# Two-layer gated attention on eight cores: the way to the first score reordered, and the cross attention's weight products moved between the passes

## The chip, the cores and the metric

One Trainium2 chip, eight cores, one launch. Every core runs the same program on its own copy of the inputs (its own 128 of the 1024 rows stand first) and writes 128 rows of the output; the cores don't talk to each other. The metric is the device time in microseconds of the slowest core, as the median of the runs. Engines: TensorE (PE, with its weight loads PEld), VectorE (DVE), ScalarE (ACT), GpSimd (POOL), and SyncE (SP), which issues the DMAs.

## The reference, cut to what matters

The first of four stages is slot attention: the 1024 rows of x, normalized, are slots; 6404 context rows give keys and values.

```
Pn = rmsnorm(P, input_norm_w); k_proj = Pn @ Wk.T; v_proj = Pn @ Wv.T
for _ in range(3):
    sn = rmsnorm(slots, slot_norm_w)
    q_proj = sn @ Wq.T
    scores = einsum('bkd,bmd->bkm', q_proj, k_proj) * SCALE
    attn = softmax(scores, axis=-2)                      # over the slots
    attn = attn / (sum(attn, axis=-1) + EPS)
    updates = einsum('bkm,bmd->bkd', attn, v_proj)
    slots = gru_cell(updates, slots, wih, whh, bih, bhh)
```

Behind it come a top-8 mixture of 64 experts, a cross attention with 16 heads over the same context (its `Wq`, `Wkv`, `Wo` enter the kernel as products per head, `Wq Wk^T` and `Wv Wo`), and a second mixture of 8 experts. Each is added to x with a tanh gate.

## The kernel before

The context is 51 tiles of 128 rows (`UT = 51`). Slot attention makes three passes (`it` 0 to 2) over them. A step j of a pass has, on PE, six score matmuls (`scores(j + 3)`, each 128x512, in fp16 high and low parts: `slot_qh`, `slot_ql` against `ctx_rms_t_hi`, `ctx_rms_t_lo`), and the values (`values(j)`, three groups of 128x129 matmuls into banks 4 to 6). DVE takes the maximum (L1109), ACT the exp (L974) and the high part of the scaled context row (`slot_vh`, L980), DVE its low part (`slot_vl`), POOL the low part of the exps (`slot_exps_lo`, L1080). `LEAD = 3` scores stand ahead of the values. Score banks are two pairs in passes 0 and 1, three in pass 2. Pass 2 (`own`) needs the updates of the core's own 128 slots alone, so its values are 3 matmuls a step, and the work of ACT for a row (exp, row copy) takes about as long as that of PE.

Between the passes stands a GRU over the new slots (gates on PE, sigmoid and tanh on ACT, the rest on DVE and POOL) and the making of the new queries (`SlotQueries`: `products`, `mean_squares`, `roots`, `scale`, `highs`, `lows`). Where PE would be idle, `keep_awake` (L61) issues matmuls of zeros.

`Opening` is the way to the first score, written out by hand for each engine (`load`, `gpsimd`, `vector`, `tensor`, `scalar`): load x, the context in chunks (`CHUNKS`), and `slot_w` (nine 128x128 blocks); statistics of x, its normalized and scaled rows `xr` (named `ctx_ln_rows` in the trace, since they lie there), their transpose, the product of the query and key weights (`slot_wqk`) and the queries `slot_qh`, `slot_ql`; and for the context statistics per row tile (`stats`, L458), factors per chunk (`squares`, `roots`, `scales`), scaled rows (`scaled_rows`, some on POOL: `POOL_ROWS`), transposes by groups of four tiles (`turn`), and their high and low parts (`high`, `low`). What isn't needed for the first score is done in the steps of pass 0, after the tables `STATS`, `SQUARES`, `ROOTS`, `SCALES`, `TURNS`, `LN_SCALES`, `SLOTS`.

`Joins` makes the cross attention's weight products: `total` and `const` (a constant row of the output), and four rounds of `product`, sixteen heads in all, each round copied out of two banks by ACT or DVE. All of it stands at the end of pass 2. The four weight tensors lie in the last quarter of `w0`, the first experts' weights, so that the DMA of that quarter (L754) waits for the products. In pass 2 and the passes before, the rows of the context's layer norm for the cross attention are transposed, one per step or per six steps (`LN_TURNS`, `turn_ln`), and copied by ACT in pass 2 (L960). Semaphores alone order the engines; each engine issues in program order.

## Time and profile before

| | us |
|---|---|
| median of 3 runs (832.19 to 832.25) | 832.24 |
| profiled execution | 832.17 |
| its span on core 3, the slowest | 830.5 |
| spans of the cores, shortest to longest | 825.9 to 830.5 |
| opening, to the first exp (core 3) | 27.9 |
| pass 0, to the last values | to 175 |
| pass 1 | first exp at 194.7 |
| pass 2 | first exp at 357.8, block ends at 446.6 |

The device time is the span and 1.7 us around it. PE is busy 803.9 us of the span, DVE 558.3, POOL 490.0, ACT 475.4. A time in the timeline counts from the core's first instruction. "[1.74 <- ACT ... L960]" behind a row says that the engine was idle for 1.74 us before it, and whose end released it. A matmul of two halves in fp32 shows as two instructions.

### The profile page before, as it was taken

The page shows a single profiled execution, that of the slowest core. Times are in us where ns is not written, and L with a number is a line of the kernel's source. Part 1 is how long each engine was busy: PE and PEld are TensorE (multiplying, and loading weights), DVE is VectorE, ACT ScalarE, POOL GpSimd, SP SyncE. Part 2 cuts the span into 40 slices and gives each one's busy share as a digit, 9 for nine tenths or more (in the row PEclk, how much of TensorE's full clock was granted, in tenths as well). Part 3 has the DMA queues.
Part 4 walks back from the last instruction along what each step waited for, and adds up shares of the span by engine and source line. Part 5 has one row for each costly group of instructions (what it writes and reads, how often), then busy time and mean ns, then how long its engine had stood idle before and what let it go on. Part 6 is the DMA issues. An engine that isn't in the chain of part 4 may idle for free. (4 is left out here: it accounts for less than half of the span.)

```text
span 830.5 us, 16776 instructions; the slowest of 8 cores (825.9 to 830.5 us)
## 1 busy us (share of the span) xinstructions
PE 803.9 (97%) x6157; PEld 489.2 (59%) x6157; DVE 558.3 (67%) x1215; ACT 475.4 (57%) x975; POOL 490.0 (59%) x603
## 2 busy tenths in 40 slices
PE   6899999999999999999999999999999999999998
PEld 3577677755777777445555766555444444444458
DVE  4889887767888888599984487783764466421133
ACT  3577777666666666689986645335334433444441
POOL 2788888835988888257860056445445555555630
PEclk8999999999999999999999999999999999999999
DMA  8800000000000000000005600000000000000000
GB/s 209 219 3 2 2 2 1 2 1 1 2 2 2 2 2 2 2 0 2 1 2 178 229 1 2 1 1 1 2 0 1 1 1 0 1 1 1 0 1 4
DMA packets 11410, 18.38 MB, mean 22 GB/s; under 512 B 960, under 2 KB 10688, under 8 KB 10816
## 3 DMA queue, kind: packets, MB, share of 16 engines
q1 hardware_dynamic: 11328, 17.32, 7.0%
q8 instruction: 48, 0.79, 0.4%
q14 instruction: 34, 0.28, 0.1%
HBM read 17.25 MB, written 0.07 MB: 21 GB/s over the span
## 5 line engine op out<-in xcount | busy, mean ns | idle before, releaser
L1776 POOL TENSOR_TENSOR x_exps_lo<-x_exps 128x512 f16<-128x512 f32 (+2 forms) x204 | 171.0, 841 | 180.5 <-ACT x_exps L1760 140.8
L1760 ACT ACTIVATE x_exps<-ps 128x512 f32<-128x512 f32 (+2 forms) x255 | 130.2, 512 | 181.3 <-PE ps L1690 180.9
L1080 POOL TENSOR_TENSOR slot_exps_lo<-slot_exps 128x1024 f16<-128x1024 f32 (+1 forms) x102 | 189.0, 1854 | 43.9 <-ACT slot_exps L974 43.2
L1109 DVE TENSOR_REDUCE slot_mx<-ps 128x1 f32<-128x1024 f32 x153 | 186.3, 1218 | 16.0 <-PE ps L791 13.2
L974 ACT ACTIVATE slot_exps<-ps,slot_nb 128x1024 f32<-128x1024 f32 x153 | 168.9, 1104 | 12.5 <-DVE slot_nb L1112 11.2
L1798 DVE TENSOR_REDUCE run_max<-ps 128x1 f32<-128x512 f32 (+1 forms) x208 | 130.2, 664 | 51.3 <-PE ps L1663 48.7
L789 PE MATMUL ps<-slot_qh,ctx_rms_t_hi 128*128 128x512 f16 x302 | 114.7, 380 | 5.1 <-ACT slot_exps L974 3.4
L980 ACT ACTIVATE slot_vh<-ctx_rows,slot_rec 128x129 f16<-128x129 f32 x153 | 61.7, 404 | 92.7 <-DVE slot_rec L1120 92.7
L790 PE MATMUL ps<-slot_ql,ctx_rms_t_hi 128*128 128x512 f16 x302 | 114.5, 379 | 0.0
L791 PE MATMUL ps<-slot_qh,ctx_rms_t_lo 128*128 128x512 f16 x302 | 114.5, 379 | 0.0
L1789 DVE TENSOR_TENSOR x_exps_lo<-x_exps 128x512 f16<-128x512 f32 (+1 forms) x51 | 33.3, 652 | 83.9 <-PE ps L1702 73.0
L1699 PE MATMUL ps<-x_exps,ctx_ln_rows 128*128 128x512 bf16 (+2 forms) x255 | 87.5, 343 | 0.0
L1700 PE MATMUL ps<-x_exps,ctx_ln_rows 128*128 128x512 bf16 (+2 forms) x255 | 87.1, 341 | 0.0
L1690 PE MATMUL ps<-q_shifted_hi,ctx_ln_t 128*128 128x512 f16 (+2 forms) x255 | 85.7, 336 | 0.0
L1702 PE MATMUL ps<-x_exps_lo,ctx_ln_rows 128*128 128x512 f16 (+2 forms) x255 | 85.3, 334 | 0.2 <-POOL x_exps_lo L1776 0.2
L1689 PE MATMUL ps<-q_shifted_lo,ctx_ln_t 128*128 128x512 f16 (+2 forms) x255 | 85.5, 336 | 0.0
L1688 PE MATMUL ps<-q_shifted_hi,ctx_ln_t 128*128 128x512 f16 (+2 forms) x255 | 85.3, 335 | 0.1
L1133 DVE SCALAR_TENSOR_TENSOR slot_vl<-ctx_rows,slot_rec,slot_vh 128x129 f16<-128x129 f32 x102 | 64.7, 635 | 26.7 <-ACT slot_vh L980 25.0
L819 PE MATMUL ps<-slot_vl,slot_exps 128*128 128x129 f16 x851 | 73.3, 221 | 1.4 <-DVE slot_vl L1133 1.3
L826 PE MATMUL ps<-slot_vh,slot_exps_lo 128*128 128x129 f16 x851 | 73.2, 221 | 1.1 <-POOL slot_exps_lo L1080 1.1
L812 PE MATMUL ps<-slot_vh,slot_exps 128*128 128x129 f16 x851 | 73.1, 221 | 0.0
L1663 PE MATMUL ps<-ctx_ln_t,q_hi 128*128 128x512 f16 (+1 forms) x208 | 69.3, 372 | 1.2 <-DVE run_max L1798 0.7
(262 smaller groups left out, 1200.8 us busy)
## 6 DMA issues: line engine op xcount, KB each, us to landing
ffn_w<-in_ffn_w SPq DMA_DIRECT2D x1, 6144.0 KB, 25.7
ffn_w<-in_ffn_w SPq DMA_DIRECT2D x1, 2176.0 KB, 13.6
ffn_w<-in_ffn_w SPq DMA_DIRECT2D x1, 2048.0 KB, 9.4
ctx_rows<-in_ctx SPq DMA_DIRECT2D x1, 1024.0 KB, 11.2
ctx_rows<-in_ctx SPq DMA_DIRECT2D x1, 896.0 KB, 10.8
ctx_rows<-in_ctx SPq DMA_DIRECT2D x1, 768.0 KB, 7.1
slot_w<-in_slot_w SPq DMA_DIRECT2D x1, 576.0 KB, 9.4
x_rows<-in_x SPq DMA_DIRECT2D x1, 512.0 KB, 7.4
```

The source lines that it names most:

```text
L789: pe.matmul(o, k.pth[:, tile(j)], qh[:, half(h)], start=True, stop=False)
L790: pe.matmul(o, k.pth[:, tile(j)], ql[:, half(h)], start=False, stop=False)
L791: ins = pe.matmul(o, k.ptl[:, tile(j)], qh[:, half(h)], start=False, stop=True)
L974: act.activation(e[:, j % R, :].rearrange("p (h n) -> p h n", h=2), ps[:, b:b + 2, :], ACT.Exp, bias=nb[:, j % R, :], accum_out=sums[:, j ...
L1080: pool.tensor_tensor(el[:, q, at], e[:, q, at], top(e[:, q, at]), ALU.subtract).then_inc(el_ready, 1)
L1109: m_chain(dve.tensor_reduce(mx[:, q, :], ps[:, b:b + 2, :], AX.XY, ALU.max))
L1690: pe.matmul(o, k.n_t[:, j, 1, :], qh[:, b, w], start=False, stop=True).then_inc(s_ready, 1)
L1699: pe.matmul(o, k.n_rows[:, j, 0, :], eh, start=j == 0, stop=False)
L1700: pe.matmul(o, k.n_rows[:, j, 1, :], eh, start=False, stop=False)
L1760: act.activation(e[:, u % R, 0:w], ps[:, u % NSB, 0:w], ACT.Exp).then_inc(exp_done, 1)
L1776: pool.tensor_tensor(el[:, q, 0:w], e[:, q, 0:w], top(e[:, q, 0:w]), ALU.subtract).then_inc(pool_low, 1)
L1798: dve.tensor_reduce(runmax[:, h, g:g + 1], ps[:, bank(use), 0:keys], AX.X, ALU.max).then_inc(side_free, 1)
```

## The change

Four things, in one kernel.

1. The loads: x in two parts (the core's own tile, then seven tiles in another order of rows, 3584 bytes a partition), the first third of `slot_w` next, then the context, in five chunks instead of four; the rest of `slot_w` last.
2. The opening's order on each engine. PE: the slot weights' transposes and product ahead of xr's. DVE: four statistics instead of twelve ahead of `slot_ql`; the rest move into the steps (steps 0 to 7 have three each, before steps 0 to 5). ACT and POOL take over copies, squares and a scale; the second group of context rows is turned between the first and second score; the product for `slot_wvi` moves to step 46.
3. `Joins`: products 0 and 1 behind the gates of pass 0, `total` ahead of pass 1 and `const` behind its third score, products 2 and 3 behind the gates of pass 1. Zero matmuls there are fewer. The three zero matmuls that open the accumulators come behind the first three scores.
4. Pass 2: a layer norm row every 5 steps and not every 6; three zero matmuls behind each of the last values.

PE in the opening, in program order, as a difference (minus is before). `slot_exps` with `slot_wqk` is the product that gives the queries, `ident,ctx_rows` are the turns of the context.

```order
 L61 MATMUL ps<-zero_h 128x512 x24
-L536 MATMUL ps<-ident,ctx_ln_rows 128x128 x8
-L539 MATMUL ps<-ident,slot_w 128x128
-L540 MATMUL ps<-ident,slot_w 128x128
-L542 MATMUL ps<-slot_w,slot_wqv_t 128x128
+L552 MATMUL ps<-ident,slot_w 128x128
+L553 MATMUL ps<-ident,slot_w 128x128
+L61 MATMUL ps<-zero_h 128x512 x5
+L556 MATMUL ps<-slot_w,slot_wqv_t 128x128
+L61 MATMUL ps<-zero_h 128x512 x4
+L562 MATMUL ps<-ident,ctx_ln_rows 128x128 x8
+L566 MATMUL ps<-slot_exps,slot_wqk 128x512
```

The weights' transposes and product now stand in front of the transposes of xr, with nine zeros between.

DVE between win_scaled and the first maximum, before:

```order
L479 TENSOR_SCALAR ctx_rms_v<-ctx_root_recips 128x8
L458 BN_STATS ctx_stats<-ctx_rows 128x6 x2
L461 BN_AGGR ctx_mv<-ctx_stats 128x2 x2
L445 TENSOR_SCALAR slot_exps<-ps 128x512
L458 BN_STATS ctx_stats<-ctx_rows 128x6 x10
L461 BN_AGGR ctx_mv<-ctx_stats 128x2 x10
L467 TENSOR_TENSOR ctx_msq<-ctx_mv 128x12
L468 TENSOR_SCALAR ctx_msq<-ctx_mv 128x12
L469 SCALAR_TENSOR_TENSOR ctx_msq<-ctx_msq,ctx_mv 128x12
L451 SCALAR_TENSOR_TENSOR slot_ql<-ps,win_scaled,slot_qh 128x512 x2
L508 SCALAR_TENSOR_TENSOR ctx_rms_t_lo<-ps,ctx_rms_t_hi 128x512
```

and now:

```order
L460 TENSOR_SCALAR slot_exps<-ps 128x512 [waits xr_turned]
L498 TENSOR_SCALAR ctx_rms_v<-ctx_root_recips 128x8 [waits c_roots]
L460 TENSOR_SCALAR slot_exps<-ps 128x512 [waits xr_turned]
L477 BN_STATS ctx_stats<-ctx_rows 128x6 [waits ld_ctx1]
L477 BN_STATS ctx_stats<-ctx_rows 128x6 x3
L480 BN_AGGR ctx_mv<-ctx_stats 128x2 [waits c_stats] x4
L468 SCALAR_TENSOR_TENSOR slot_ql<-ps,win_scaled,slot_qh 128x512 [waits pro_q_high,win_ready]
L527 SCALAR_TENSOR_TENSOR ctx_rms_t_lo<-ps,ctx_rms_t_hi 128x512 [waits c_pth]
L468 SCALAR_TENSOR_TENSOR slot_ql<-ps,win_scaled,slot_qh 128x512 [waits pro_q_high]
```

Eight statistics and the squares are gone from in front of slot_ql, a second copy of xr has come, and the low part of the first context group stands between the two halves of slot_ql.

PE at the seam from pass 0 to pass 1, behind the last gates, now (before: L61 x10, then L243, L247 x2, L243, L842 x9, and the scores):

```order
L61 MATMUL ps<-zero_h 128x512 x3
L189 MATMUL ps<-ffn_w 128x128 x16
L244 MATMUL ps<-slots_t,slot_wqk 128x512
L248 MATMUL ps<-slot_exps,mean_w 128x512 x2
L244 MATMUL ps<-slots_t,slot_wqk 128x512
L170 MATMUL ps<-ffn_w 128x128 x8
L807 MATMUL ps<-slot_qh,ctx_rms_t_hi 128x512
```

Sixteen matmuls of the weight products (`ffn_w` is where the weights lie) replace seven zeros, and `total` replaces the nine.

The diff, cut to its core:

```diff
-    BANKS = ((1, 3), (5, 7), (1, 3), (5, 7))
-    SUM_BANK, CONST_BANK = 5, 7
+    BANKS = ((6, 7), (4, 5), (6, 7), (4, 5))
+    SUM_BANK, CONST_BANK = 7, 7
...
-CHUNKS = [(0, 8), (8, 20), (20, 36), (36, UT)]
+CHUNKS = [(0, 8), (8, 12), (12, 20), (20, 36), (36, UT)]
...
+    HEAD_STATS = 14
+    STATS = {**{n: (14 + 3 * n, min(17 + 3 * n, 36)) for n in range(8)}, **{8 + n: (36 + n, 37 + n) for n in range(UT - 36)}}
+    SQUARES, ROOTS, SCALES = {1: 2, 7: 3, 22: 4}, {2: 2, 8: 3, 23: 4}, {2: 2, 8: 3, 23: 4}
+    LN_SCALES = {1: 0, 3: 1, 5: 2, 10: 3, 25: 4}
+    SMALL_STEP = 4
...
-    POOL_ROWS = (1, 3, 6, 8, 9, 10, 11)
+    POOL_ROWS = (1, 3, 5, 7, 9, 11)
+    WVI_STEP = 46
...
-        sp.dma_start(k.x[:, :, :], a["x"].rearrange("(i p) d -> p i d", p=P)).then_inc(k.ld_x, 16)
+        sp.dma_start(k.x[:, 0, :], a["x"][0:P, :]).then_inc(k.ld_x, 16)
+        sp.dma_start(k.x[:, 1:TT, :], a["x"][P:T, :].rearrange("(p i) d -> p i d", i=TT - 1)).then_inc(k.ld_x, 16)
+        sp.dma_start(k.slot_w[:, 0:3 * D], a["slot_w"][:, 0:3 * D]).then_inc(k.ld_slot_w, 16)
...
+        sp.dma_start(k.slot_w[:, 3 * D:9 * D], a["slot_w"][:, 3 * D:9 * D]).then_inc(self.w_rest, 16)
...
-        for c in range(2):
-            pool.wait_ge(self.scaled, c + 1)
-            for j in self.POOL_ROWS:
-                if self.chunk_of(j) == c:
-                    pool.tensor_scalar(k.rows[:, j, 0:D], k.rows[:, j, 0:D], self.rms_v[:, j:j + 1], 1.0,
-                                       ALU.mult, ALU.mult).then_inc(self.rows_pool, 1)
-            if c == 0:
-                for i in range(TT):
-                    pool.tensor_scalar(self.xn[:, i, :], k.x[:, i, :], self.x_sc[:, 0, i:i + 1], self.x_sc[:, 1, i:i + 1],
-                                       ALU.mult, ALU.add).then_inc(self.xn_ready, 1)
+        pool.wait_ge(self.scaled, 1)
+        self.rows_beside(pool, 0)
+        self.squares_beside(pool, 1)
+        self.slot_rows(pool, range(0, 2))
+        self.scales(pool, chain, 1)
+        pool.wait_ge(self.scaled, 2)
+        self.rows_beside(pool, 1)
+        self.slot_rows(pool, range(2, TT))
...
-        self.scales(dve, chain, 0)
+        for h in range(2):
+            dve.wait_ge(self.xr_turned, h + 1)
+            dve.tensor_scalar(q.t[0][:, half(h)], k.ps[:, self.XR_BANK + h, :], 1.0, None, ALU.mult).then_inc(self.xr_copied, 1)
+            if h == 0:
+                self.scales(dve, chain, 0)
         dve.wait_ge(k.ld_ctx[1], 16)
-        self.stats(dve, 8, 10)
-        dve.wait_ge(self.xr_turned, 2)
-        dve.tensor_scalar(q.t[0][:, half(1)], k.ps[:, self.XR_BANK + 1, :], 1.0, None, ALU.mult).then_inc(self.xr_last, 1)
-        self.stats(dve, 10, 20)
-        self.squares(dve, 1)
+        self.stats(dve, 8, 12)
         dve.wait_ge(self.win_ready, 1)
         for h in range(2):
             dve.wait_ge(self.q_high, h + 1)
             dve.scalar_tensor_tensor(out=q.ql[:, half(h)], in0=k.ps[:, self.Q_BANK + h, :], scalar=k.win_s[:, :],
                                      in1=q.qh[:, half(h)], op0=ALU.mult, op1=ALU.subtract).then_inc(q.low, 1)
-        self.low(dve, 0)
-        self.scales(dve, chain, 1)
+            if h == 0:
+                self.low(dve, 0)
+        dve.wait_ge(k.ld_ctx[2], 16)
+        self.stats(dve, 12, self.HEAD_STATS)
...
+        elif j == self.WVI_STEP:
+            pe.wait_ge(self.w_rest, 16)
+            pe.matmul(self.k.ps[:, self.BANK, 0:3 * D], self.wqv_t[:, D:2 * D], self.k.slot_w[:, 3 * D:6 * D], start=True, stop=True).then_inc(self.w_ps, 1)
...
-        self.high(act, 0)
+            if h == 0:
+                self.high(act, 0)
+        self.scaled_rows(act, (4, 6))
         self.roots(act, 1)
+        act.wait_ge(self.scaled, 2)
+        self.scaled_rows(act, (8, 10))
         self.high(act, 1)
-        act.wait_ge(self.w_ps, 2)
-        act.activation(k.wvi[:, :], ps[:, self.W_BANK, 0:3 * D], ACT.Copy, scale=k.cols[:, C_WIN:C_WIN + 1]).then_inc(self.w_copied, 1)
...
+        if j == self.WVI_STEP + 3:
+            act.wait_ge(self.w_ps, 2)
+            act.activation(self.k.wvi[:, :], self.k.ps[:, self.BANK, 0:3 * D], ACT.Copy, scale=self.k.cols[:, C_WIN:C_WIN + 1]).then_inc(self.w_copied, 1)
...
-                {3 + 6 * n: LN_COUNT[0] + LN_COUNT[1] + n for n in range(LN_COUNT[2])})
+                {3 + 5 * n: LN_COUNT[0] + LN_COUNT[1] + n for n in range(LN_COUNT[2])})
...
+                    pe.wait_ge(joins.copied[2 * it - 2], 2)
+                    if it == 1:
+                        joins.total(pe)
+                    else:
+                        keep_awake(k, pe, Joins.SUM_BANK, AWAKE)
...
                 for j in range(LEAD):
                     scores(j)
+                    if not it and j == 0:
+                        opening.turn(pe, 1)
                 if not it:
 
-                    pe.wait_ge(opening.xr_copied, 1)
-                    pe.wait_ge(opening.xr_last, 1)
-                    pe.wait_ge(opening.w_copied, 2)
-                    zero_sums()
+                    pe.wait_ge(opening.xr_copied, 2)
+                    pe.wait_ge(opening.w_copied, 1)
+                else:
+                    pe.wait_ge(joins.copied[2 * it - 1], 2)
+                zero_sums()
+                if it == 1:
+                    joins.const(pe)
                 if own:
                     for j in range(UT + 1):
                         if j + LEAD < UT:
                             scores(j + LEAD)
                         if j >= 1:
                             early_gates(j - 1)
-                            if j == UT - 2:
-                                pe.wait_ge(exp_done, n0 + UT - 1)
-                                joins.product(pe, 0)
                             values(j - 1)
                         turn_ln(ln_turn(it, j))
-                        if j == UT - 5 or j == UT - 4:
+                        if j >= UT - 3:
 
                             pe.wait_ge(nt_done, UT)
-                            keep_awake(k, pe, ln_bank(it), 1)
-                        elif j == UT - 3:
-                            joins.total(pe)
-                        elif j == UT - 2:
-                            keep_awake(k, pe, GR, 2)
-                        elif j == UT - 1:
-                            pe.wait_ge(exp_done, n0 + UT)
-                            joins.const(pe)
-                            keep_awake(k, pe, GR, 2)
-                    pe.wait_ge(joins.const_copied, 1)
-                    joins.product(pe, 1)
-                    joins.product(pe, 2)
+                            keep_awake(k, pe, ln_bank(it), 3 if j < UT else AWAKE_LAST)
...
                 if own:
-                    joins.product(pe, 3)
-
-                pe.wait_ge(z_ready, gates_before(it) + 1)
-                keep_awake(k, pe, GZ, AWAKE_OWN if own else AWAKE_GATES)
+                    keep_awake(k, pe, GZ, AWAKE_OWN)
+                else:
+
+                    keep_awake(k, pe, GZ, 3)
+                    pe.wait_ge(nz_ready, gates_before(it) + 1)
+                    joins.product(pe, 2 * it)
+                    pe.wait_ge(rh_ready, gates_before(it) + 2)
+                    joins.product(pe, 2 * it + 1)
...
+                    for odd in range(2):
+                        joins.act_copy(act, 2 * it - 1, odd)
...
-            for odd in range(2):
-                joins.act_copy(act, 3, odd)
...
+                    for odd in range(2):
+                        joins.dve_copy(dve, 2 * it - 2, odd)
...
+                if it == 1:
+                    joins.dve_sum(dve)
...
+                    elif j == 0:
+                        joins.dve_const(dve)
```

## Rows read from the trace of the kernel before

**Rows 1.** The cores: span and mean granted TensorE clock of two of the eight.
```profile
core 0: 827.1 us, clock 0.996
...
core 3: 830.5 us, clock 0.996
```

**Rows 2.** Stages of core 3: busy us (count) of PE, PEld, DVE, ACT, POOL; PEclk, DMA.
```profile
10.00:20.00 10.00, 5.35 (x18) 3.34 (x19) 5.48 (x39) 5.75 (x19) 3.10 (x8) 0.66 0.93 241
...
100.00:200.00 100.00, 97.16 (x920) 65.32 (x917) 74.25 (x142) 67.66 (x141) 68.26 (x67) 1.00 0.01 2
```

**Rows 3.** The timeline of core 3's opening: start, duration, engine, line, operation, [idle before].
```profile
1.30 0.56 SPq L354 DMA_DIRECT2D ctx_rows<-in_ctx  x1
...
8.20 1.65 DVE L422 BATCH_NORM_STATS2 n_stats<-x_rows 128x6 f32<-128x128 f32 x8 [6.72 <-DMA x_rows<-in_x]
...
12.54 0.16 DVE L436 TENSOR_TENSOR n_rms_scale<-n_scale,n_rms_scale 128x8 f32<-128x8 f32 x1
...
13.83 1.97 PE L536 MATMUL ps<-ident,ctx_ln_rows 128*128 128x128 f32 x8 [5.50 <-POOL ctx_ln_rows L375]
...
14.50 0.14 DVE L440 TENSOR_SCALAR win_scaled<-cols_sb 128x1 f32<-128x1 f32 x1
...
18.42 1.02 PE L546 MATMUL ps<-slot_exps,slot_wqk 128*128 128x512 f32 x2
...
19.65 2.02 DVE L458 BATCH_NORM_STATS2 ctx_stats<-ctx_rows 128x6 f32<-128x128 f32 x10
...
19.70 3.45 POOL L385 TENSOR_SCALAR ctx_ln_rows<-x_rows,n_scale 128x128 f32<-128x128 f32 x8
...
20.07 0.66 ACT L611 ACTIVATE slot_qh<-ps,win_scaled 128x512 f16<-128x512 f32 x1
...
21.62 0.81 PE L551 MATMUL ps<-slot_w,slot_wqv_t 128*128 128x384 f32 x2
...
22.90 1.40 DVE L451 SCALAR_TENSOR_TENSOR slot_ql<-ps,win_scaled,slot_qh 128x512 f16<-128x512 f32 x2
...
24.95 0.39 PE L789 MATMUL ps<-slot_qh,ctx_rms_t_hi 128*128 128x512 f16 x1 [1.66 <-DVE ctx_rms_t_lo L508]
...
27.91 1.11 ACT L974 ACTIVATE slot_exps<-ps,slot_nb 128x1024 f32<-128x1024 f32 x1 [3.35 <-DVE slot_nb L1112]
```

**Rows 4.** The timeline of core 0, the same first statistics.
```profile
4.68 1.65 DVE L422 BATCH_NORM_STATS2 n_stats<-x_rows 128x6 f32<-128x128 f32 x8 [3.19 <-DMA x_rows<-in_x]
```

**Rows 5.** DMA issues, one of them: tile, queue, count, KB, us to landing.
```profile
ctx_rows<-in_ctx SPq DMA_DIRECT2D x1, 512.0 KB, 8.5
```

**Rows 6.** The timeline of core 3 from pass 0 to pass 1.
```profile
183.76 0.70 DVE L1203 TENSOR_TENSOR ps<-ps,slot_exps_lo 128x512 f32<-128x512 f32 x1
...
183.77 2.32 PE L61 MATMUL ps<-zero_h 128*128 128x512 f16 x10
...
187.98 0.69 ACT L262 ACTIVATE slot_exps<-ps,eps_1e 128x512 f32<-128x512 f32 x1
...
189.77 2.11 PE L842 MATMUL ps<-zero_h 128*128 128x512 f16 x9
...
194.68 1.11 ACT L974 ACTIVATE slot_exps<-ps,slot_nb 128x1024 f32<-128x1024 f32 x1 [2.66 <-DVE slot_nb L1112]
```

**Rows 7.** The timeline of core 3 at the end of pass 2.
```profile
431.96 0.39 PE L61 MATMUL ps<-zero_h 128*128 128x512 f16 x1 [1.74 <-ACT ctx_ln_t L960]
...
435.13 1.12 ACT L974 ACTIVATE slot_exps<-ps,slot_nb 128x1024 f32<-128x1024 f32 x1 [1.83 <-DVE slot_nb L1112]
...
436.74 0.70 DVE L1147 SCALAR_TENSOR_TENSOR slot_vl<-ctx_rows,slot_rec,slot_vh 128x129 f16<-128x129 f32 x2 [0.20 <-ACT slot_vh L980]
...
439.27 2.06 PE L188 MATMUL ps<-ffn_w 64*128 64x128 f32 x32
...
441.25 0.33 PE L925 MATMUL ps<-ident,slot_exps 128*128 128x128 f32 x1
...
443.91 1.47 PE L61 MATMUL ps<-zero_h 128*128 128x512 f16 x6
...
445.27 1.08 ACT L202 ACTIVATE wqk_heads<-ps 128x512 f32<-128x512 f32 x2
```

94 lines of the change are left out of this document (45 added, 49 removed).

## The prediction

> **What bounds the kernel now.** I read the page first, then the cores, then stages, and the timeline only where the stages show gaps. All eight cores do the same work without talking to each other and the slowest sets the time: core 3 takes 830.5 us, core 0 827.1 [rows 1]. In a stage inside the passes TensorE (PE) is busy 97% of the time at the full clock, ahead of every other engine [rows 2]. So what TensorE has to issue there costs its full price, and what it does not issue there is gained. The stretch from 10 to 20 us is different: PE is busy 5.35 us of 10 and its granted clock averages 0.66 [rows 2]. There, and between and behind the passes, a chain of small steps sets the time. The change works on these places alone: the opening, the two seams between the passes, the end of pass 2.
>
> The opening of core 3 [rows 3]: x lands, and the DVE statistics start at 8.20; the factors of x are ready at 12.70; the transposes of the normalized x begin at 13.83, after 5.50 us in which PE had nothing, and go at half clock (1.97 us for eight). The products with wqk follow from 18.42. Then the chain passes to DVE: ten BN_STATS (2.02 us from 19.65) with their aggregates and squares stand in its queue ahead of slot_ql, which comes only at 22.90; ctx_rms_t_lo follows, and the first score starts at 24.95, the first exp at 27.91. From there PE is full. On core 0 x lands at 4.68 instead of 8.20 [rows 4], 3.5 us sooner, and this is about the 3.4 us by which its span is shorter [rows 1]: what the opening gains or loses reaches the end one to one.
>
> **The opening, step by step (core 3).** I keep x at 8.20 and walk the new order with the durations of [rows 3]. The factors stay at 12.70: W's transposes and wqv_t now run in the gap of 5.50 us, and the extra ScalarE (ACT) copy of 256 columns stands where ACT waited. ACT's four rows of xr get the wqk copy between them, so xr is complete near 14.8, and the first half is transposed by 14.4 at full clock (half of 1.97, halved again). DVE is free at 14.64, after win_scaled, and copies the first half (0.66, as ACT's slot_qh of the same size): 15.3. The first product with wqk (1.02) ends at 16.35. slot_qh of half 0 (0.66) ends at 17.05. PE meanwhile turns group 0 (four transposes at full clock, 0.5, and 0.1 of wait) and then runs the second product: 18.05; slot_qh of half 1 ends at 18.75. DVE has done only four statistics (about 1.15 with aggregates) and the second copy by 17.5, then slot_ql of half 0 (0.70), ctx_rms_t_lo (0.7), and slot_ql of half 1, which now waits for ACT and ends at 19.6. So the second half of the first score, which began at 24.95 + 3 x 0.22 = 25.60, begins at 19.65: **5.95 us earlier**. Bounds: 6.3 if ACT's small steps overlap better; 4.5 if the chain that now fills ACT and POOL before the first exp (context tiles 4 and 6, roots, a scale by POOL, tiles 8 and 10, ctx_rms_t_hi of group 1) ends late. In my walk it ends at 21.85 and the first exp is due at 21.9, so that cover is thin.
>
> What it costs later. (1) The product for wvi (128x384, 0.81 us, behind the turns today, when PE has nothing to do) moves to step 46 of pass 0, where PE is full; the last 0.17 of the row overlaps what follows, so **+0.65**. Its ACT copy falls before the last exp, and PE works on gates then: nothing. (2) DVE has six more statistics inside the loop, so steps 6 and 7 carry three each as steps 0 to 5 do; POOL has six slot rows (3.45 us for eight) between its last turn work and its first slot_exps_lo, and the squares of two chunks; ACT waits in step 3 for a scale from POOL. PE runs full today with three statistics in a step, so I charge **+0.5** (0 to 1.5). (3) turn(1) moves between the first two scores, in front of the wait for the first exp (2.96 us from the first score): nothing. If that cover were gone it costs 0.5.
>
> The x load is now two transfers and a third of slot_w goes ahead of the context. Why x lands at 8.20 on one core and 4.68 on another [rows 3, 4] the trace does not say, so this has bounds from both sides: nothing, if the late engine is late whatever the pieces, and 1.5 us of gain, if x lands on core 3 as on core 0: the factors stand behind four statistics of the context's first chunk, which lands 8.5 us after its issue at 1.30 [rows 3, 5], at 9.8, and the two together then end at 11.2 instead of 12.70. On the other side one more issue of 0.56 us [rows 3] delays most of x by half a us. I take 0, the row of core 3 itself. The Trainium skill ("DMA: Bandwidth & Descriptors", Bandwidth, Measured) advises batching into transfers of at least 1 MiB and calls those under 64 KB dominated by descriptors. By that the split of 512 KB into 64 and 448 should hurt. The rows show no price for size, since the same 512 KB took 3.5 us longer on one core than on the other. By the page the sum would be worse by some tenths, by the rows it is open.
>
> **Seam from pass 0 to pass 1.** Today PE fills it with ten zero matmuls from 183.77 and nine from 189.77, 0.22 us each [rows 6]. Now: three zeros (0.65), then products 0 and 1, sixteen matmuls. The same sixteen took 1.98 us from 439.27 to the next start at 441.25 [rows 7]. They wait for DVE's first less_z, which ends at 184.46 [rows 6], so the first product of the queries starts at 186.4 and not 185.93 (the end of ten zeros). The first Ln of the mean squares (187.98) follows one to one, **+0.4**, and everything to the first exp at 194.68 with it. total() takes about the time of the nine zeros it replaces. The copies: DVE's two lie in its wait for the roots, ACT's two (1.08 for two such [rows 7]) in its wait of 2.66 before the first exp [rows 6]. Without that cover they would cost 1.1. Behind the third score stand now three zeros that were ahead of the pass (0.65) and const() (0.25), and DVE must copy o_const before the first slot_vl, on which PE's second group of values waits (about 0.5 more). PE is full there: 1.4, less some 0.7 that PE stands still today in the first steps for POOL and DVE, **+0.7**. Bounds for the seam: 0.4 to 2.0. **Seam from pass 1 to 2**: the same +0.4 (0.2 to 1.0); one zero matmul more costs nothing, since ACT's exp and row copies take as long as PE there.
>
> **End of pass 2** [rows 7]. Three things go. (a) PE stands 1.74 us at 431.96 for ACT's last copy of a transposed context row, with the last score queued behind it; the last exp then waits 1.83 us and starts at 435.13. With a row every 5 steps and not 6, the last one is done at step 38, and the exp starts at 433.3. (b) total, const and three products with two forced waits stand between the last values. Today the last low row is ready at 437.44, 2.31 after the exp's start, so it is 435.6 then. The values of row 49 go at 435.3, three zeros and a gate (0.65 + 0.2) come behind, and the last values end near 436.35 and not 439.27. (c) Products 1 and 2 (1.98) hold the transpose of the updates to 441.25. Now six zeros (1.3) do: 437.65. That is **-3.6** (2.6 to 3.9). In the gates product 3 goes from PE, so the six zeros from 443.91 start 0.9 earlier and no longer hold the last transpose, and ACT's last two copies (1.08 to 446.35), the last thing before the block's end, are gone; DVE and the table load end it near 445.2 on today's scale: **-1.15** (0.6 to 1.3). The DMA of the rest of w0 goes out 90 us earlier, and nothing waits for it then or now.
>
> **The sum.** -5.95 + 0.65 + 0.5 + 0.4 + 0.7 + 0.4 - 3.6 - 1.15 = -8.05 us. The profiled execution took 832.17 us (span 830.5), the median of the runs is 832.24, the same within 0.1. Forecast **824.1 us**.
>
> **The rivals.**
> - *x lands early on the late cores* as well. For it: core 3 is late by 3.5 us for the same bytes, and 128 long rows replace 896 short ones. Against: nothing shows that the count of pieces is the cause. 1.5 less: 822.6. Chance 0.22.
> - *The first steps pay back.* POOL and ACT get the work that DVE had before the first score; if their chain is late before the first exp and again in steps 1 to 3, the opening gives 1.0 less and the steps cost 1.5 and not 0.5: 2.0 more, 826.1. For it: the margin of 0.05 us in my walk. Against: in that opening ACT and POOL stand idle much of the time today. Chance 0.18.
> - *Slower:* the same stretch at half clock in both seams and at the end of pass 2, since zeros are replaced there by products that wait. Three times 3.4 is 10.2, more than the 8.05, so 834.3. It decides from the third stretch on. Against it: the waits there are below 2 us, not 5.5 [rows 3, 7]. Chance 0.02.
> - *No change:* the late core keeps its end because something past the passes (a load) sets it. Against: the span followed x one to one. Chance 0.02.
>
> **How the numbers follow.** The forecast case has 0.50, with its own range of 822.9 to 825.3. The range of 820.9 to 827.6 takes in early x with the seams at their low bounds and, above, the first steps' payback with the seams near 2; about 0.04 lies below and 0.1 above. A measurement of this kernel tells 0.2% (1.7 us) from no change. Faster by more: 0.96; within: 0.02; slower: 0.02.
>
> **What the changed profile would show.** First exp on core 3 near 22 if x lands at 8.2; full clock from 10 to 20 us; ctx statistics no longer ahead of slot_ql. The first exp of pass 1 about 0.4 later after the last gate than now. No wait of PE on the row copy near the end of pass 2, the last exp 1.8 us sooner behind the one before it, no product between the last values and the transpose of the updates. I am wrong if PE shows gaps after the first exp, if the seams lose more than 2 us together, or if the late cores' x moves by more than 1.5 us.

## The result, and the profile after

The changed kernel takes **822.62 us** (median of 4 runs, 822.24 to 822.72), the kernel before beside it 832.25 (832.19 to 832.62): a ratio of 0.9882, 95% interval 0.9866 to 0.9898, 9.6 us less. Forecast were 824.1 with a range of 820.9 to 827.6. The time is the one given for the rival of an early x, 822.6, but the parts below show another make-up. In five of the experiments TensorE's granted clock stood at 0.81 for 160 us behind the passes on some or all cores; their times are not comparable with the others and they are read by their stages ahead of it.

The cores [rows 1], and two stages of core 3 [rows 2], in the changed kernel:

```profile
core 0: 820.6 us, clock 1.000
...
core 3: 819.6 us, clock 1.000
core 4: 820.9 us, clock 1.000
```

```profile
10.00:20.00 10.00, 8.33 (x39) 3.78 (x37) 9.07 (x40) 7.50 (x23) 7.12 (x21) 1.00 1.01 280
100.00:200.00 100.00, 97.97 (x942) 67.25 (x939) 73.50 (x147) 67.70 (x139) 67.11 (x60) 1.00 0.01 2
```

The cores now end within 1.3 us of each other, where it was 4.6, and the clock from 10 to 20 us is 1.00 instead of 0.66. The opening of core 3 [rows 3] in the changed kernel, by the timeline:

```profile
6.23 1.65 DVE L439 BATCH_NORM_STATS2 n_stats<-x_rows 128x6 f32<-128x128 f32 x8 [4.75 <-DMA x_rows<-in_x]
...
10.57 0.15 DVE L453 TENSOR_TENSOR n_rms_scale<-n_scale,n_rms_scale 128x8 f32<-128x8 f32 x1
...
11.85 0.63 PE L562 MATMUL ps<-ident,ctx_ln_rows 128*128 128x128 f32 x4 [1.06 <-POOL ctx_ln_rows L382]
...
13.41 1.10 PE L566 MATMUL ps<-slot_exps,slot_wqk 128*128 128x512 f32 x2
...
16.82 0.39 PE L819 MATMUL ps<-slot_qh,ctx_rms_t_hi 128*128 128x512 f16 x1 [0.31 <-DVE ctx_rms_t_lo L527]
...
19.78 1.11 ACT L1003 ACTIVATE slot_exps<-ps,slot_nb 128x1024 f32<-128x1024 f32 x1 [0.41 <-DVE slot_nb L1137]
```

And of core 4, the slowest one now:

```profile
7.53 1.64 DVE L439 BATCH_NORM_STATS2 n_stats<-x_rows 128x6 f32<-128x128 f32 x8 [6.04 <-DMA x_rows<-in_x]
...
21.08 1.11 ACT L1003 ACTIVATE slot_exps<-ps,slot_nb 128x1024 f32<-128x1024 f32 x1 [0.41 <-DVE slot_nb L1137]
```

From x's first statistics to the first exp it is 13.55 us on both cores; before it was 19.71 on core 3. The first seam of core 3 [rows 6]:

```profile
176.80 0.81 PE L61 MATMUL ps<-zero_h 128*128 128x512 f16 x3
...
179.53 1.12 PE L244 MATMUL ps<-slots_t,slot_wqk 128*128 128x512 f32 x2
...
181.55 0.69 ACT L263 ACTIVATE slot_exps<-ps,eps_1e 128x512 f32<-128x512 f32 x1 [0.62 <-PE ps L248]
...
188.24 1.11 ACT L1003 ACTIVATE slot_exps<-ps,slot_nb 128x1024 f32<-128x1024 f32 x1 [1.50 <-DVE slot_nb L1137]
```

From the first zero matmul to the first Ln of the mean squares it is 4.75 us, before 4.21. The end of pass 2 of core 3 [rows 7]:

```profile
427.51 1.12 ACT L1003 ACTIVATE slot_exps<-ps,slot_nb 128x1024 f32<-128x1024 f32 x1
...
429.11 0.70 DVE L1174 SCALAR_TENSOR_TENSOR slot_vl<-ctx_rows,slot_rec,slot_vh 128x129 f16<-128x129 f32 x2 [0.20 <-ACT slot_vh L1009]
...
430.76 1.46 PE L61 MATMUL ps<-zero_h 128*128 128x512 f16 x6
432.06 0.27 PE L946 MATMUL ps<-ident,slot_exps 128*128 128x128 f32 x1
...
433.90 1.47 PE L61 MATMUL ps<-zero_h 128*128 128x512 f16 x6 [0.27 <-ACT slot_exps L1054]
```

The last exp no longer waits, and from it to the transpose of the updates it is 4.55 us, before 6.12.

The same exp (L974 before, L1003 after) can be looked up in both traces, and so the gain can be followed from stage to stage. Core 3 against core 3, in us, minus is sooner; in the stages from the fifth exp to the router all eight cores agree within 0.13, and behind the router they don't:

| stage | forecast | measured |
|---|---|---|
| x's first statistics | 0 | -1.97 (slowest core against slowest: -0.67) |
| from there to the first exp | -5.95 | -6.16 |
| to the fifth exp | +0.5 | +0.76 |
| fifth to the 46th exp | 0 | -0.06 |
| 46th exp to the zeros of the gates (wvi) | +0.65 | +0.46 |
| seam 1: to the first exp of pass 1 | +0.4 | +0.53 |
| its next seven exps | +0.7 | +0.70 |
| seam 2: to the first exp of pass 2 | +0.4 | +0.74 |
| pass 2 to its 50th exp | 0 | -0.69 |
| last exp | -1.83 | -1.93 |
| from it to the first product of the router | -2.92 | -2.60 |
| from there to the end | 0 | -0.68 (-0.28 to -0.90 by core) |

### The profile page after: what moved, and what is told of

Same layout as the page of the kernel before. It is cut to its first block and busy times, and to the rows that moved or that the text cites. A ratio compares the mean times of both kernels' runs of the same rounds, so it can differ in the third digit from the quotient of the medians.

```text
span 820.7 us, 16791 instructions; the slowest of 8 cores (819.6 to 820.9 us)
## 1 busy us (share of the span) xinstructions
PE 802.2 (98%) x6152; PEld 487.6 (59%) x6152; DVE 559.2 (68%) x1214; ACT 474.0 (58%) x976; POOL 493.0 (60%) x616
## 5 line engine op out<-in xcount | busy, mean ns | idle before, releaser
L1003 ACT ACTIVATE slot_exps<-ps,slot_nb 128x1024 f32<-128x1024 f32 x153 | 168.8, 1103 | 5.1 <-DVE slot_nb L1137 3.6
L842 PE MATMUL ps<-slot_vh,slot_exps 128*128 128x129 f16 x851 | 73.2, 221 | 0.1
```

What stands on the lines that cost most here:

```text
L1003: act.activation(e[:, j % R, :].rearrange("p (h n) -> p h n", h=2), ps[:, b:b + 2, :], ACT.Exp, bias=nb[:, j % R, :], accum_out=sums[:, j ...
```

## The experiments

**x in one transfer again.**

```diff
-        sp.dma_start(k.x[:, 0, :], a["x"][0:P, :]).then_inc(k.ld_x, 16)
-        sp.dma_start(k.x[:, 1:TT, :], a["x"][P:T, :].rearrange("(p i) d -> p i d", i=TT - 1)).then_inc(k.ld_x, 16)
+        sp.dma_start(k.x[:, :, :], a["x"].rearrange("(i p) d -> p i d", p=P)).then_inc(k.ld_x, 16)
...
```

> The kernel after the change, with x loaded by one transfer in rows of 512 bytes, as before the change. The prediction took 0 for the new form of this load; the ledger of the two traces has x's first statistics between 6.2 and 7.5 us on all cores now, where they were between 4.7 and 8.2. Theory A (the form of the load evens the cores out): the first statistics spread over some 3.5 us again, the latest core near 8.2, and the slowest core ends 0.7 us later, 823.3. Theory B (the landing has nothing to do with the form, and another load ahead or behind it, or chance, moved it): spread of 1.3 us as now, 822.6. Everything behind the first statistics should be as in the changed kernel within 0.3 us by both.

Ratio to the kernel before 1.0174 (1.0161 to 1.0188), with the clock at 0.81 behind 445 us on all cores of the profiled execution. In the opening, core 0's timeline and core 5's:

```profile
5.04 1.65 DVE L438 BATCH_NORM_STATS2 n_stats<-x_rows 128x6 f32<-128x128 f32 x8 [3.56 <-DMA x_rows<-in_x]
...
9.47 0.39 ACT L612 ACTIVATE slot_wqv_t<-ps 128x256 f32<-128x256 f32 x1 [1.60 <-PE ps L552]
```

```profile
7.79 1.65 DVE L438 BATCH_NORM_STATS2 n_stats<-x_rows 128x6 f32<-128x128 f32 x8 [6.30 <-DMA x_rows<-in_x]
```

The spread is 3.0 us again, so the form of the load evens the cores out (theory A), but the latest is at 7.8 and not 8.2. The slowest core's first exp comes at 21.33, in the changed kernel at 21.08. The early cores gain nothing. With x at 5.04 on core 0 the first exp still comes at 19.71, since ACT then stands 1.60 us for the transposes of slot_w (the second row), whose copy is in its queue ahead of the second root of x. PE comes to these transposes only at 9.05, with no idle time behind the 24 zero matmuls that open its queue: with x early, these zeros bound the opening.

**x in two transfers, the second in short rows.**

```diff
-a["x"][P:T, :].rearrange("(p i) d -> p i d", i=TT - 1)
+a["x"][P:T, :].rearrange("(i p) d -> p i d", p=P)
```

> The kernel after the change, with x in two transfers as now, but the second in 896 rows of 512 bytes instead of 128 rows of 3584. Theory A1 (long rows even the cores out): the spread of x's first statistics is near 3.5 us and the latest near 8.2 to 8.7 us (0.5 for the second issue), 823.3 to 823.8. Theory A2 (the split does it): as the changed kernel, 822.6, latest near 7.5.

No ratio: its executions lay between 826 and 922 us, and in all but one of them two or more cores had a mean clock of 0.964 or less. That one took 826.06, with its slowest core at 823.2, where the changed kernel's stood at 820.9. Core 5:

```profile
9.28 0.87 DVE L439 BATCH_NORM_STATS2 n_stats<-x_rows 128x6 f32<-128x128 f32 x4 [7.79 <-DMA x_rows<-in_x]
```

Spread 3.7, latest 9.28, slowest first exp 23.90, of which 1.07 is a granted clock at the lower level from 14.8 to 18.2 us on this core. So it is the long rows (theory A1); the split by itself costs, by this one trace. With short rows x's latest core is at 7.75 to 8.20 (one transfer, three traces) or 9.28 (two), with long rows at 6.92 to 7.71 (eight traces): the two ranges nearly touch, and their means are 0.6 apart. This is the place where the page "DMA: Bandwidth & Descriptors" of the Trainium skill (Bandwidth, Measured) spoke against the split, since it asks for transfers of at least 1 MiB and calls those under 64 KB dominated by descriptors. The traces agree with it for rows of 512 bytes, where two transfers landed later than one, and not for the long rows, where x in two transfers and in three, below, was there sooner.

**The opening without its nine zero matmuls.**

```diff
-        keep_awake(k, pe, self.Q_BANK, 5)
...
-        keep_awake(k, pe, self.Q_BANK, 4)
```

> The kernel after the change without the nine zero matmuls (five and four) in the gap of the opening; the products with slot_w stay there. Theory C (the zeros are what keeps the clock up): the granted clock falls from 1.00 to about 0.66 in the window 10 to 20 us as in the kernel before, the eight transposes of x take 1.97 us again and not 1.26, the products and turns behind them twice as long too; first exp about 2 us later, 824.6. Theory D (the products with slot_w in the gap and the shorter gap are enough): clock 1.00, first exp unchanged, 822.6.

Ratio 1.0199 (1.0181 to 1.0217), with the clock at 0.81 behind 445 us on all cores of the profiled execution, so it was run once more:

> The changed kernel without the nine zero matmuls in the gap of the opening, once more, for its time under a whole clock behind 445 us. Its first trace had the first exp 1.05 to 2.4 us later behind x's first statistics, with a granted clock of 0.83 between 10 and 20 us. Theory C (the zeros hold the clock up and that is worth about 2 us): 824.4. Theory D (nothing): 822.6.

825.97 us, ratio 0.9905 (0.9885 to 0.9924). Core 2, the window from 10 to 20 us, and its timeline:

```profile
10.00:20.00 10.00, 7.81 (x24) 4.17 (x24) 7.73 (x38) 6.33 (x19) 4.89 (x14) 0.66 1.01 256
```

```profile
12.37 1.97 PE L560 MATMUL ps<-ident,ctx_ln_rows 128*128 128x128 f32 x8 [1.98 <-POOL ctx_ln_rows L382]
14.33 2.04 PE L564 MATMUL ps<-slot_exps,slot_wqk 128*128 128x512 f32 x2
```

The transposes take 1.97 us and the first product 2.04 instead of 1.10: the lower of the two levels, which this core had from 11.1 us on, in the middle of an idle stretch of 1.98 us. The first exp comes 1.1 to 2.5 us later behind x, and the slowest core's router product at 441.91 instead of 440.25. Theory C holds: 1.7 us of the opening's gain are these zeros. The rest of the 3.4 us in the time is a clock of 0.81 in the last 12 to 15 us of one die: the slowest core without it, core 4, ends at 822.5, 1.6 later than the changed kernel's slowest. On this chip the kernel before took 833.69, 1.4 more than where the changed kernel was measured, and the two ratios, 0.9905 and 0.9882, are 1.9 us apart.

**The context rows of the last pass turned every 6 steps.**

```diff
-                {3 + 5 * n: LN_COUNT[0] + LN_COUNT[1] + n for n in range(LN_COUNT[2])})
+                {3 + 6 * n: LN_COUNT[0] + LN_COUNT[1] + n for n in range(LN_COUNT[2])})
```

> The kernel after the change with the context rows of the last pass turned every 6 steps again instead of every 5. In the two traces the last exp came 1.93 us sooner behind the one before it, and the exps of the last pass from the first to the 50th took 0.65 us less, which the prediction had not. Theory E (the pace of the turns gives both): both are lost, 822.6 + 1.93 + 0.65 = 825.2. Theory F (the wait for the last copy now stands at step 48 instead of 46, behind the last score, so the last exp is not held by the pace of 6; the pace gives the 0.65 alone): 823.2 plus what the wait at step 48 holds of the last values, at most 1.0. Theory G (neither: both came from the products taken out of the end): 822.6.

Ratio 1.0191 (1.0178 to 1.0205), again with the lower clock on all cores. Ahead of it nothing moves: pass 2 to its 50th exp +0.01 to +0.11, the last exp -0.02, the router's product 0.00. With the wait at step 48 the pace of the turns is worth nothing, and theory E falls. Whether it was the wait's place (F) or the products taken out (G) is open until the next:

**The same, with the wait where it was.**

```diff
-                        if j >= UT - 3:
+                        if j >= UT - 5:
```

> The changed kernel with turns every 6 steps in the last pass, and with TensorE's wait for the last copied row (with its zero matmuls) from step 46 on, as before the change, instead of step 48. The pace alone had cost nothing (+0.05 and -0.02 us). Theory L (the place of the wait held the last score): the last exp comes 1.9 us later again behind the one before it, router's product 1.9 later. Theory M (it was the products that stood there): unchanged within 0.2.

825.4 us, ratio 0.9914 (0.9898 to 0.993). Core 3 at the end of pass 2:

```profile
426.29 0.82 PE L61 MATMUL ps<-zero_h 128*128 128x512 f16 x3 [1.74 <-ACT ctx_ln_t L989]
...
429.89 1.11 ACT L1003 ACTIVATE slot_exps<-ps,slot_nb 128x1024 f32<-128x1024 f32 x1 [2.27 <-DVE slot_nb L1137]
```

The wait of 1.74 us is back, to the hundredth, and the last exp is 2.37 later on every core. Theory L: with a turn every 6 steps it is the place of the wait. Of the 2.37, 1.93 is what the change had gained. The other 0.43 is the edit's own: step 46 now issues three zero matmuls ahead of the last score (0.22 each), where the kernel before had one.

The pace of 5 with the old place of the wait was not run. The changed kernel's trace shows what it would do. Its last copy of a turned row, on core 3:

```profile
415.52 0.37 ACT L989 ACTIVATE ctx_ln_t<-ps 128x256 f16<-128x256 f32 x1
```

It ends at 415.89, and PE's step 46 comes past 424. So a wait at step 46 would find the row there. Either half of the edit takes the 1.93 away, the pace or the place, and my step (a) named one of the two.

**The changed kernel once more.** On another chip, as a control of the lower clock:

> The changed kernel itself, unaltered, on this chip. Four kernels that differ from it by a few lines took 846 to 849 us on one chip, with a granted clock of 0.81 between about 445 and 606 us on one or both dies, which costs 22.3 to 25.2 us of span, while the kernel before took 832 there and was not slowed. Theory H (it is the chip: the changed kernel and its variants run at 0.81 there alike): about 845. Theory I (each variant brings it by what it does differently): 822.6 again, clock 1.00.

822.55 us, ratio 0.9882 (0.9868 to 0.9896), clock 1.00 on all cores in all four executions, every stage within 0.1 of the first trace from the fifth exp on. Theory H could not be tried, since this chip was another one than that of the first four experiments.

**Each half alone.** The kernel before with only the moved products, their total and constant, and the new end of the last pass:

```diff
-    BANKS = ((1, 3), (5, 7), (1, 3), (5, 7))
-    SUM_BANK, CONST_BANK = 5, 7
+    BANKS = ((6, 7), (4, 5), (6, 7), (4, 5))
+    SUM_BANK, CONST_BANK = 7, 7
...
+                    joins.product(pe, 2 * it)
+                    pe.wait_ge(rh_ready, gates_before(it) + 2)
+                    joins.product(pe, 2 * it + 1)
...
```

> The kernel before with only the second half of the change: the weight products, their total and constant between the passes and the new end of the last pass; the opening as before, x in one transfer. By the ledger, on every core against the kernel before: first seam +0.54 to the first exp and +0.70 behind it, second seam +0.74, last pass -0.65 to its 50th exp, last exp -1.93, from there to the router's product -2.60: -3.2 in sum, so 829.0 if the clock is whole. Theory J (the stages don't depend on each other): each of these within 0.1. Rival K (some of these came from the new opening's shift of work in pass 0, the -0.65 above all): the last pass gives nothing, 829.7. If the fall of the clock at 445 us comes from these products' new place, it shows here and not in the kernel with the new opening only.

828.53 us, ratio 0.9954 (0.9941 to 0.9967). Seams +0.54, +0.70 and +0.54, last exp -1.93, to the router -2.60, the same on all cores. But pass 2 gives nothing (+0.12): rival K has the number. With only the new opening and the product for wvi in step 46:

```diff
...
+        elif j == self.WVI_STEP:
+            pe.wait_ge(self.w_rest, 16)
+            pe.matmul(self.k.ps[:, self.BANK, 0:3 * D], self.wqv_t[:, D:2 * D], self.k.slot_w[:, 3 * D:6 * D], start=True, stop=True).then_inc(self.w_ps, 1)
...
```

> The kernel before with only the first half of the change: the new opening, with x in two transfers, and the product for the values' weights in step 46 of the first pass. By the ledger: first exp 6.1 us sooner behind x's first statistics, +0.76 to the fifth exp, +0.45 from the 46th to the gates, so 832.2 - 0.7 (x's latest core) - 6.1 + 0.8 + 0.4 = 826.6 if the clock is whole. If the fall of the clock at 445 us comes from a fuller TensorE in the first 30 us or from cores that start in step, it shows here and not in the kernel with the moved products only.

828.32 us, ratio 0.995 (0.9936 to 0.9964): 1.7 more than worked out. The opening and pass 0 are as expected (-6.15, +0.77, +0.45), pass 2 to its 50th exp gives nothing here either (0.0), and the time is lost at the old end of pass 2. There core 0 has, in the windows and the timeline:

```profile
426.00:430.00 4.00, 4.00 (x20) 2.43 (x18) 1.82 (x5) 1.19 (x4) 0.05 (x1) 0.57 0.00 0
```

```profile
420.37 0.50 DVE L1149 TENSOR_TENSOR slot_exps_lo<-slot_exps 128x128 f16<-128x128 f32 x1
...
425.45 0.39 PE L61 MATMUL ps<-zero_h 128*128 128x512 f16 x1 [2.32 <-ACT ctx_ln_t L986]
...
428.98 2.22 PE L171 MATMUL ps<-ffn_w 128*128 128x128 f32 x16
```

and core 2, on which the clock stays whole:

```profile
426.00:430.00 4.00, 4.00 (x40) 3.29 (x40) 2.09 (x6) 2.17 (x7) 0.19 (x1) 1.00 0.02 4
```

PE stood 2.32 us there for the row copy on all eight cores, and between 0.3 us before the end of this wait and 1.1 us behind it the clock fell on six of them, which lose 1.5 to 1.7 us to the router's product; cores 2 and 6 lose none. The wait is 0.58 longer than the 1.74 of the kernel before, and a stall 5 us ahead of it is worth just that: the DVE instruction at 420.37 takes 0.50 instead of 0.27 on every core, and the exp behind it starts 2.18 after the one before instead of 1.60. In the kernel before the same stall stands in the middle of pass 2 (below), the wait is 1.74 and no core's clock falls there. That the longer wait brings the fall is likely by this, and not shown. So the halves sum to 3.9 + 4.1 = 8.0 us and the whole gives 9.85: each half alone still has the stall, and the new opening alone has the fall of the clock at a wait that the new end of the pass takes away.

**Product 3 behind the queries' products in the second seam**, and four zeros for six ahead of the transpose of the updates:

```diff
                     else:
-                        keep_awake(k, pe, Joins.SUM_BANK, AWAKE)
+                        joins.product(pe, 3)
...
-                    joins.product(pe, 2 * it + 1)
+                    if not it:
+                        joins.product(pe, 1)
...
-    AWAKE_OWN, AWAKE_LAST = 6, 6
+    AWAKE_OWN, AWAKE_LAST = 6, 4
```

> The changed kernel with product 3 moved in the second seam: behind the second product of the queries, in place of the nine zero matmuls, and not ahead of the first one. Also four zero matmuls instead of six ahead of the last pass's transpose of the updates. In the changed kernel the first product of the queries in this seam starts 0.85 us after its input (slots_t) is ready, since product 3 stands ahead of it, and the mean squares 0.7 us after theirs; and the nine zeros hold the first score by 0.37. Theory N (the second seam's +0.54 is TensorE's queue order): first exp of the last pass 0.7 us sooner behind the last gate, and 0.2 sooner at the transpose: 821.7. Rival O (the chain waits for another engine there as well, DVE's copies first): within 0.1 of the changed kernel, 822.5. Rival P (the clock falls without the zeros): 3.4 us at half clock beside full work, 824 or more.

823.08 us, ratio 0.9876 (0.9861 to 0.9892). The second seam of core 3 in the changed kernel:

```profile
342.12 2.06 PE L189 MATMUL ps<-ffn_w 64*128 64x128 f32 x32
342.57 0.68 DVE L1230 TENSOR_TENSOR slots_t<-ps,slot_exps 128x512 f32<-128x512 f32 x1
...
344.11 1.13 PE L244 MATMUL ps<-slots_t,slot_wqk 128*128 128x512 f32 x2
...
352.82 1.11 ACT L1003 ACTIVATE slot_exps<-ps,slot_nb 128x1024 f32<-128x1024 f32 x1 [1.68 <-DVE slot_nb L1137]
```

and with product 3 moved:

```profile
342.07 1.16 PE L189 MATMUL ps<-ffn_w 64*128 64x128 f32 x16
...
343.35 1.10 PE L244 MATMUL ps<-slots_t,slot_wqk 128*128 128x512 f32 x2
...
352.23 1.11 ACT L1004 ACTIVATE slot_exps<-ps,slot_nb 128x1024 f32<-128x1024 f32 x1 [1.68 <-DVE slot_nb L1138]
```

0.54 sooner on every core and 0.24 more at the end: the seam's price is the order of PE's queue (theory N), at 0.5 and not 0.7. The time doesn't show it (ratio 0.9876 against 0.9882, inside the intervals). The cores of one die end at 818.3 to 819.5, those of the other at 820.3 to 821.3, with a clock of 0.81 from 807 us on.

**x in three pieces**, with statistics and aggregates piece by piece:

```diff
-        dve.wait_ge(k.ld_x, 32)
-        for i in range(TT):
-            dve.bn_stats(self.x_st[:, i, :], k.x[:, i, :]).then_inc(self.x_stats, 1)
+        for lo, hi, loaded in ((0, 1, k.ld_x), (1, 4, self.ld_x2), (4, TT, self.ld_x3)):
+            dve.wait_ge(loaded, 16)
+            for i in range(lo, hi):
+                dve.bn_stats(self.x_st[:, i, :], k.x[:, i, :]).then_inc(self.x_stats, 1)
...
```

> The changed kernel with x in three transfers (64, 192 and 256 KB, in rows of 512, 1536 and 2048 bytes), each with its own semaphore, and the statistics and aggregates of each piece taken when it is there. Behind the last landing stand four statistics and four aggregates instead of eight and eight: 1.1 us less, less about 0.45 for one more issue on the queue, which also puts slot_w and the first context chunk off by 0.45. Theory Q (x's latest core sets the time): slowest core's first exp 0.6 us sooner than its 21.1, near 20.5, so 821.9. Rival R (on the early cores of the other runs the first exp did not come before 19.5 to 19.8 however early x was, so another load sets a floor, and it moves up by 0.45 here): the early cores near 20.1, the late ones near 20.5, 821.9 to 822.3. Rival S (short pieces land late, as with rows of 512 bytes): up to 824.

823.22 us, ratio 0.9878 (0.986 to 0.9897). Core 2, whose first exp is the latest:

```profile
3.23 0.29 DVE L442 BATCH_NORM_STATS2 n_stats<-x_rows 128x6 f32<-128x128 f32 x1 [1.74 <-DMA x_rows<-in_x]
...
4.67 0.68 DVE L442 BATCH_NORM_STATS2 n_stats<-x_rows 128x6 f32<-128x128 f32 x3 [0.93 <-DMA x_rows<-in_x]
...
6.06 0.88 DVE L442 BATCH_NORM_STATS2 n_stats<-x_rows 128x6 f32<-128x128 f32 x4 [0.50 <-DMA x_rows<-in_x]
...
9.38 0.27 PE L555 MATMUL ps<-ident,slot_w 128*128 128x128 f32 x1
...
9.80 0.38 ACT L616 ACTIVATE slot_wqv_t<-ps 128x256 f32<-128x256 f32 x1 [1.95 <-PE ps L556]
...
20.02 1.11 ACT L1006 ACTIVATE slot_exps<-ps,slot_nb 128x1024 f32<-128x1024 f32 x1 [0.42 <-DVE slot_nb L1140]
```

The slowest first exp is at 20.02 instead of 21.08, more than the 0.6 of theory Q. But x no longer sets it: ACT stands 0.5 to 1.95 us on all eight cores for the transposes of slot_w, which PE reaches with no idle time behind its 24 opening zeros, between 8.20 and 9.38, the later the later its clock rose (4.7 to 7.1 us). So there is a floor, as rival R has it, and on the cores with early x it is these zeros and not another load. Again the cores with a whole clock end at 818.8 to 819.8, and two (2 and 3) at 821.4 and 820.8 with 0.81 behind 808.

**Both.**

> The changed kernel with both edits that gained on undisturbed cores: product 3 behind the queries' products in the second seam and four zero matmuls at the end (0.54 and 0.24 us sooner on every core), and x in three transfers with the statistics taken piece by piece (slowest core's router product 0.9 to 1.1 us sooner, at 439.2 instead of 440.1 to 440.3). Theory T (the two are apart in time and add up): the slowest core's router product near 438.4, all cores between 437.4 and 438.5, and 822.6 - 0.8 - 1.0 = 820.8 where the clock stays whole to the end. Rival U (cores that reach the last layer closer together lose more clock in the last 15 us, where it stood at 0.81 on one die in the two traces of the single edits): the slowest die 1.6 to 2.0 us later, 822.6, no gain over the changed kernel.

843.07 us, ratio 1.0129 (1.0109 to 1.0149): slower than the kernel before. The windows behind the passes on core 3, and on core 1 of the same execution:

```profile
480.00:600.00 120.00, 120.00 (x752) 69.45 (x751) 75.95 (x129) 45.14 (x110) 56.86 (x90) 0.81 0.00 1
```

```profile
480.00:600.00 120.00, 118.92 (x800) 67.93 (x801) 84.09 (x145) 51.01 (x116) 64.21 (x92) 1.00 0.01 1
```

and its cores:

```profile
core 1: 819.5 us, clock 1.000
core 2: 841.0 us, clock 0.964
core 3: 841.2 us, clock 0.964
core 4: 840.9 us, clock 0.965
core 5: 841.2 us, clock 0.965
core 6: 819.5 us, clock 1.000
```

In the seam and at the end the two edits are both there (0.53 and 0.23), and up to the router the slowest core stands at 438.87, the changed kernel's at 440.25: theory T, 0.5 short of its 438.4, of which 0.3 is a slowest first exp at 20.30 and not 20.02. Cores with a whole clock end at 818.3 to 819.5. Rival U named a loss of clock, in another stretch (the last 15 us) and ten times smaller than the 22 us from 443 us on; its reason, cores closer together, is not shown. No version here beats the changed kernel clear of the noise.

## Why the prediction was right, and where it was wrong

- **The opening** was right in its mechanism and nearly in size: the chain from x to the first exp is 6.16 shorter (5.95), PE's clock is whole, and no context statistics beyond four stand ahead of slot_ql. The zeros in the gap carry 1.7 of it by the runs without them (1.1 to 2.5 by core).
- **"I take 0" for x** failed. The latest core's x comes 0.67 sooner (7.53 for 8.20), and the traces with long rows have it at 6.92 to 7.71. The rival of an early x had the sign and the cause (fewer, longer rows), but its mechanism is not what happened: late cores did not land like the early ones of before (4.7); early ones became later and late ones earlier. That its 822.6 is the measured time is chance, the sum of other terms.
- **The early steps** were +0.76 for +0.5, inside the bounds (step 6 takes three statistics, but step 7 one); between 20 and 60 us PE waits three times for slot_vl on core 3, 1.0 us in sum. **wvi** cost 0.45 and not 0.65, with and without the rest of the change.
- **Seam 1** was right: +0.53 and +0.70 for +0.4 and +0.7. **Seam 2** was +0.74 for +0.4; +0.54 is the queue order, shown by both the half with the products alone and the moved product 3. The other 0.2 appears only when both halves are in.
- **The end of pass 2** was right in sum (-4.53 for -4.75), and step (a) had half of the reason. What holds the last score is that PE waits for the last copy at step 46, ahead of it. "With a row every 5 steps and not 6" takes that wait away by the trace (the copy ends 8 us ahead of step 46). But the change also moves the wait to step 48, and with it there the row every 5 steps has no effect. I read the diff's new number as the cause and took the moved condition for cosmetic.
- **Pass 2 and the stretch behind the passes** were not in the sum at all: -0.69 and -0.68. Of the first, 0.58 sits at one place, where before one DVE instruction starts 0.22 late and takes 0.55 instead of 0.27:

```profile
390.81 0.55 DVE L1123 TENSOR_TENSOR slot_exps_lo<-slot_exps 128x128 f16<-128x128 f32 x1 [0.22 <-issue]
```

```profile
385.48 0.27 DVE L1148 TENSOR_TENSOR slot_exps_lo<-slot_exps 128x128 f16<-128x128 f32 x1
```

The first row is the kernel before, the second the same operation in the changed one. The stall is there with the moved products alone, at the same place (0.50). With the new opening alone it is 36 us further on, behind the 47th exp, and costs the same 0.58 there. Only with both halves is it gone. All of this is the same on all cores. Why it stands where it does is open. The 0.68 behind the router is 0.35 some 7 us and 0.33 some 132 us behind its first product on core 3. It is gone with the moved products alone (380.6 to 380.7 us to the end on every core, before 381.0 to 381.6), and its cause is open too.
- **The clock.** The rival of one more fall did not come in the changed kernel. A few lines away it did: in the opening without the zeros, with idle stretches of 1.37 to 1.98 us, and at the end of pass 2 with the new opening alone, with one of 2.32. The argument that waits below 2 us are safe, used against the slower rival, does not hold.

So 8.05 became 9.6 mainly through three sources that the sum had at zero: x (0.67), pass 2 (0.69) and the stretch behind the router (0.68); the other terms miss by 0.5 in sum the other way. That the time fell inside the range is in part luck: nothing in the range was kept for the last two.

## What to carry to other kernels

Before pricing a new number in a schedule, find which wait it feeds and where that wait stands in the waiting engine's queue: here the number (by the trace) and the place (by a run) were each enough for the 1.93 us, and with the place changed the number was worth nothing. Where an opening waits for a load, look at the latest core and at bytes per row, let the first arithmetic start on the first piece, and then see what stands next in the other engines' queues: here it was PE's own opening zeros. Two halves of a change need not add up: a wait that one half removes can be the one at which the clock falls because of the other, so look at the granted clock of every core before a difference is put down to the code.

## What the runs showed of the hardware

- The length of one wait did not tell whether the lower of the two clock levels comes. It came with idle stretches of PE of 1.98 us (0.66 between 10 and 20 us on core 2 without the nine zeros), of 1.37 us (0.83 there on core 0 of that run) and of 2.32 us (0.57 between 426 and 430). It didn't with the same 2.32 us on cores 2 and 6 of the last one, nor with 1.74 us at the end of pass 2 on any core of the kernel before. The page "TensorE: Matmul & The Clock Gate" of the Trainium skill (Part 1) has activity release the throttle; the runs with and without the zeros agree, with 0.66 against 1.00.
- A third level, 0.81, stood for some 160 us from 443 to 447 us on in five kernels (22.3 us of span), and in the last 12 to 15 us in others. The same page describes a peak-current limit of 13/16 that takes a whole die. The level agrees (13/16 is 0.8125). The extent doesn't: it took cores 2 to 5, two of each die, in the last experiment, and cores 2 and 3 alone in two others. The kernel before, run 18 times beside these five on the same chips, had one execution of the kind (853.71 us, a mean clock of 0.96 on one die). Whether the chip or the kernel decides is open, since the changed kernel itself ran eight times on two other chips, where it never had it; closer-packed work may be what brings it, and that was not shown.
